# A small language model tower: scan tail with one decay buffer and an earlier output mix, and four other moves between engines and queues

**Trace summary.** The page is one execution under the profiler, slowest core; times in us unless marked ns, Lnnn a source line. Parts: engine busy times, 40 slices in busy tenths (PEclk is TensorE's granted clock), DMA queues, the critical chain, the costliest instruction groups (busy, mean ns, idle before and its releaser), DMA issues.

```text
span 5304.1 us, 70467 instructions
## 1 busy us (share of the span) xinstructions
PE 4404.3 (83%) x20850; PEld 1990.5 (38%) x20867; DVE 3954.0 (75%) x6729; ACT 2201.4 (42%) x2891; POOL 2275.2 (43%) x1517
## 2 busy tenths in 40 slices
PE   6888888788978888787887878878898788887985
PEld 3316342263413534154341633316333163422633
DVE  5797758877598775977669776797667977588774
ACT  1442355424453244532545325452254423554233
POOL 1593117731186312952139421493115931177311
PEclk7879898798977999788997889879898798987988
DMA  5340414413143312423134231441413403144131
GB/s 204 134 168 35 75 65 154 161 37 76 67 162 130 76 38 91 169 99 76 37 109 171 78 76 38 144 169 55 78 61 134 169 35 75 65 154 161 35 78 68
DMA packets 188484, 531.28 MB, mean 100 GB/s; under 512 B 23119, under 2 KB 67507, under 8 KB 180595
## 3 DMA queue, kind: packets, MB, share of 16 engines
q1 hardware_dynamic: 179658, 502.16, 30.3%
q0 software_dynamic: 8368, 23.73, 1.4%
HBM read 457.91 MB, written 67.11 MB: 99 GB/s over the span
## 4 chain that ended last, share of the span: by engine, by line
PE 38%; DVE 25%; issue 19%; POOL 5%; ACT 5%; DMA 4%; DVEq 3%; SPq 1%; POOLq 0%; ACTq 0%
DVE buf_scan L1864 6%; DVE part_max L2001 5%; PE ps L1505 5%; PE ps L1446 4%; PE ps L1487 3%; POOL buf_scan L792 2%; PE ps L1350 2%; PE ps L1414 2%; PE ps L1176 2%; PE ps L1372 2%; PE ps L1244 2%; DVE buf_du L1888 2%; PE ps L1198 2%; PE ps L1264 2%; PE ps L1289 2%
## 5 line engine op out<-in xcount | busy, mean ns | idle before, releaser
L792 POOL TENSOR_TENSOR buf_scan<-buf_scan,buf_decay 128x1024 f32<-128x1024 f32 x512 | 1195.5, 2356 | 153.8 <-DVE buf_scan L1864 153.8
L2001 DVE TENSOR_REDUCE part_max<-ps 128x1 f32<-128x512 f32 (+3 forms) x1216 | 730.8, 655 | 246.1 <-PE ps L1449 174.0
L1077 ACT ACTIVATE buf_decay<-ps 128x1024 f32<-128x1024 f32 (+2 forms) x640 | 594.2, 938 | 678.1 <-PE ps L1487 675.3
L993 ACT ACTIVATE ps<-buf_delta,neg_a 128x1024 f32<-128x1024 f32 x512 | 572.5, 1118 | 678.4 <-DVE buf_scan L1864 674.8
L1264 PE MATMUL ps<-buf_scan,ident 64*64 64x512 f32 x4096 | 756.9, 822 | 34.5 <-POOL buf_scan L792 32.9
L835 POOL TENSOR_SCALAR_AFFINE_SELECT buf_decay<-buf_decay 128x256 f32<-128x256 f32 (+1 forms) x384 | 186.9, 490 | 1251.9 <-ACT buf_decay L1077 1250.5
L1254 PE MATMUL ps<-w_v,pick_state 96*128 96x512 bf16 x1024 | 415.7, 498 | 332.5 <-DVE xT L1845 174.2
L1864 DVE TENSOR_TENSOR_SCAN buf_scan<-ps,xT 128x1024 f32<-128x1024 f32 x256 | 580.5, 2277 | 25.2 <-ACT ps L993 25.2
L1864 DVE TENSOR_TENSOR_SCAN buf_scan<-ps,xn 128x1024 f32<-128x1024 f32 x256 | 581.0, 2277 | 16.6 <-ACT ps L993 16.2
L1254 PEld LDWEIGHTS ps<-w_v,pick_state 96*128 96x128 bf16 x1024 | 68.5, 104 | 924.7 <-DVE xn L1845 372.5
L801 POOL TENSOR_TENSOR buf_du<-buf_du,g 128x512 f32<-128x512 f32 x128 | 162.0, 1266 | 508.1 <-DVE buf_du L1888 508.1
(11 more groups left out here) (266 smaller groups left out, 7387.1 us busy)
## 6 DMA issues: line engine op xcount, KB each, us to landing
buf_decay<-c_rows_dram SPq DMA_DIRECT2D x512, 512.0 KB, 3.8
qk_parts<-buf_delta SPq DMA_DIRECT2D x32, 768.0 KB, 4.9
buf_u<-qk_parts SPq DMA_DIRECT2D x192, 128.0 KB, 5.9
buf_decay<-sorted_h_dram SPq DMA_DIRECT2D x27, 640.0 KB, 5.8
sorted_out_dram<-buf_scan SPq DMA_DIRECT2D x27, 640.0 KB, 3.3
w_stream<-in_w_moe SPq DMA_DIRECT2D x8, 2048.0 KB, 9.6
w_stream<-w_sorted SPq DMA_DIRECT2D x8, 2048.0 KB, 7.6
buf_y<-in_c_trig SPq DMA_DIRECT2D x8, 2048.0 KB, 9.0
```

The costliest lines, as they stand in the source:

```text
L792: nc.gpsimd.tensor_tensor(scan[:, k % RING, :], scan[:, k % RING, :], c_rows[:, k % RING, :], ALU.mult).then_inc(read_out.sem, 1)
L993: nc.scalar.activation(decay[decay_slot(k)], delta[:, c, :], ACT.Exp, scale=neg_a[:, n, c:c + 1]).then_inc(decay_ready.sem, 1)
L1077: nc.scalar.activation(probs_view(n % PROBS, cols, heads), heads_view(2 + 2 * (n % SLOTS), cols, heads), ACT.Exp, scale=float(DH) ** -0.5) ...
L2001: nc.vector.tensor_reduce(part_max[:, i, s0 // HALF, heads[0]:heads[-1] + 1], raw_view(bank, cols, heads), AX_X, ALU.max)\
```

**Old kernel.**

| | before |
|---|---|
| median of 3 runs | 5310.65 us (5308.01 to 5314.05) |
| profiled execution | 5305.8 us, span 5304.1 us |
| granted TensorE clock, mean | 0.857 |
| PE busy | 4404.3 us (83%) |
| DVE busy | 3954.0 us (75%) |
| ACT busy | 2201.4 us (42%) |
| POOL busy | 2275.2 us (43%) |
| chain that ended last | PE 38%, DVE 25%, issue 19%, POOL 5%, ACT 5%, DMA 4% |

**Reference program.**

```python
def _L0_attn_ref(...):                      # selective scan, 512 channels x 16 states
    ...
    def step(h, inp):
        d_, b_, c_, u_ = inp
        dA = jnp.exp(d_[..., None] * A)
        h = dA * h + (d_ * u_)[..., None] * b_[:, None, :]
        y = jnp.einsum('ben,bn->be', h, c_)
        return (h, y)
    ...
    y = ys.transpose(1, 0, 2) + u * Dskip
    return jnp.einsum('ble,de->bld', y, out_w) + out_b

def _L0_ffn_ref(...):                       # 4 experts, top 2
    gate_scores = xf @ gate_W + gate_b
    topk_scores, topk_idx = jax.lax.top_k(gate_scores, K_TOP)
    weights = jax.nn.softmax(topk_scores, axis=-1)
    ...
    out = jnp.sum(weights[..., None] * exp_out, axis=1)
    return (out + xf).reshape(B, N, D)

def _L1_attn_ref(x, W_qkv, W_o):            # 16 heads of 16, rotary, causal
    ...
    att = jnp.einsum('bhtd,bhsd->bhts', q, k) / math.sqrt(DH)
    att = att + mask
    w = jax.nn.softmax(att, axis=-1)
    y = jnp.einsum('bhts,bhsd->bhtd', w, v)
    ...
```

**Change tried.** Five things are joined.

- Scan tail: the last four tiles (60 to 63) use only the first decay buffer, and each decay waits for the scan before it. The second buffer's banks (4 and 5) then hold the mix sums of the last four of the eight token tiles; the products of chunks 0, 1 and 2 for them are issued one chunk at a time after the additions of tiles 58, 59 and 60. The other half's products stay where they were.
- h + xn goes from VectorE to GpSimd.
- The gate's bias is laid over all partitions and added by VectorE where it copied the scores; the one-row matmuls are gone.
- The parts of the first two row groups are stored one by one as each is made, and the first quad's pieces are placed part by part; groups 2 and 3 as before.
- The copy of the values goes from VectorE's queue to ScalarE's.

```diff
+LAST_SINGLE = TILES_IN_SCAN - 4
 def decay_slot(k):
-    return 0 if k < SINGLE else k % 2
+    return k % 2 if SINGLE <= k < LAST_SINGLE else 0
...
+        def mix_bank(p):
+            return p if p < 2 else p + 2
...
-        gate_b = sb("gate_b", [1, NE])
+        gate_b = sb("gate_b", [P, NE])
...
# SyncE
+            def save_part(b, n, t):
+                made = (part_high, part_mid, part_low)[t]
+                sp.wait_ge(made.sem, made.at(b, n + 1))
+                alone(sp)
+                sp.dma_start(qk_dram[n, t], parts[:, n, t, :]).then_inc(part_out[n][t].sem, 16)
+
+            def place_part(b, r, t):
+                sp.wait_ge(part_out[r][t].sem, part_out[r][t].at(b, 16))
+                alone(sp)
+                for m, part in enumerate((Q_PARTS, K_PARTS)[r]):
+                    if part == t:
+                        src = qk_dram[r, t].rearrange("(q j d) s -> q d j s", q=2, j=4)[0]
+                        sp.dma_start(stack[0][r][DH * m:DH * (m + 1), :, :], src).then_inc(placed[0].sem, 16)
...
-                for n in range(4):
+                for g in range(2):
+                    sp.wait_ge(placed[g].sem, placed[g].at(b, 0))
+                    alone(sp)
+                for t in range(SHIFT):
+                    save_part(b, 0, t)
+                save_part(b, 1, 0)
+                place_part(b, 0, 0)
+                save_part(b, 1, 1)
+                place_part(b, 0, 1)
+                save_part(b, 1, 2)
+                place_part(b, 1, 0)
+                place_part(b, 0, 2)
+                place_part(b, 1, 1)
+                place_part(b, 1, 2)
+                for n in range(2, 4):
...
-                    if n == 1:
-                        for r in range(2):
-                            sp.wait_ge(parts_out[r].sem, parts_out[r].at(b, 16))
-                        place_quad(b, 0)
...
# GpSimd, ahead of the experts
+                pool.wait_ge(ln_norm.sem, ln_norm.at(b, 2 * NT))
+                nc.gpsimd.tensor_tensor(h[:, :, :], h[:, :, :], xn[:, :, :], ALU.add).then_inc(xn_added.sem, 1)
...
# ScalarE
-                        act.wait_ge(scan_ready.sem, scan_ready.at(b, k if k < SINGLE else k - 1))
+                        act.wait_ge(scan_ready.sem, scan_ready.at(b, k - 1 if SINGLE <= k < LAST_SINGLE else k))
...
+                act.wait_ge(v_mm.sem, v_mm.at(b, 1))
+                act.wait_ge(att_set.sem, att_set.at(b, 1))
+                nc.scalar.activation(
+                    v_ext[:, :, 0:HEADS * (DH + 1)].rearrange("p i (h d) -> p i h d", h=HEADS)[:, :, :, 0:DH],
+                    ps[:, 0:4, :].rearrange("p k (r h d) -> p (k r) h d", r=2, h=HEADS),
+                    ACT.Copy).then_inc(v_ready.sem, 1)
                 act.wait_ge(part_low.sem, part_low.at(b, 4))
...
# TensorE
+                    if k == LAST_SINGLE:
+                        pe.wait_ge(scan_ready.sem, scan_ready.at(b, LAST_SINGLE))
+                        pe.wait_ge(y_out.sem, y_out.at(b, EC - 1))
+                        alone(pe)
+                        mix_bias(range(2, 4))
+                    if k >= LAST_SINGLE and k - LAST_SINGLE < EC - 1:
+                        mix(k - LAST_SINGLE, range(NT // 2, NT))
                     if k == TILES_IN_SCAN - 2:
                         wait_b_used(pe, b, TILES_IN_SCAN - 1)
-                        pe.wait_ge(y_out.sem, y_out.at(b, EC - 1))
                         alone(pe)
                         mix_bias(range(2))
                         for e in range(EC - 1):
                             mix(e, range(NT // 2))
-                        pe.wait_ge(scan_ready.sem, scan_ready.at(b, TILES_IN_SCAN - 1))
-                        alone(pe)
-                        mix_bias(range(2, 4))
-                        for e in range(EC - 1):
-                            mix(e, range(NT // 2, NT))
...
                             for c in range(DC):
-                                mm(ps[:, 4, i * NE:(i + 1) * NE], xT[:, c, span(i)], gate_w[:, c, :],
-                                   start=(c == 0), stop=False)
-                            last = mm(ps[:, 4, i * NE:(i + 1) * NE], ones_row[:, :], gate_b[:, :],
-                                      start=False, stop=True)
+                                last = mm(ps[:, 4, i * NE:(i + 1) * NE], xT[:, c, span(i)], gate_w[:, c, :],
+                                          start=(c == 0), stop=(c == DC - 1))
...
# VectorE
-                tt(all_h, all_h, all_xn, ALU.add)
                 expert_stage(0)
                 expert_stage(1)
 
                 dve.wait_ge(gate_mm.sem, gate_mm.at(b, 1))
-                nc.vector.tensor_copy(scores4[:, :, :], ps[:, 4, 0:NT * NE].rearrange("p (i e) -> p i e", e=NE))
+                tt(scores4[:, :, :], ps[:, 4, 0:NT * NE].rearrange("p (i e) -> p i e", e=NE),
+                   gate_b[:, :].unsqueeze(1).to_broadcast([P, NT, NE]), ALU.add)
...
-                for k, unit in enumerate(FIRST):
+                for unit in FIRST:
                     side_unit(*unit)
-                    if k == VALUES:
-                        keep_values()
```

More of the change, by code:

```diff
@@ L171 @@
 SCALE_AT = 8
-VALUES = 8
 FIRST = [("raw", 0, k) for k in range(RAW)] + [("rows", 0, 0)] + [("raw", 1, k) for k in range(EARLY)]
@@ L201, in build @@
         mask_cols = sb("mask_cols", [P, P], BF16)
-        ones_row = sb("ones_row", [1, P])
         ones_bf = sb("ones_bf", [BIAS_ROWS, P], BF16)
@@ L491, in build @@
         be_mm = signal("be_mm", NT // 2)
+        xn_added = signal("xn_added", 1)
         be_added = signal("be_added", NT // 2)
@@ L518, in build @@
         part_low = signal("part_low", 4)
-        parts_out = [signal(f"parts_out{n}", 16, start=1) for n in range(4)]
+        part_out = [[signal(f"part_out{n}{t}", 16, start=1) for t in range(SHIFT)] for n in range(2)]
+        parts_out = {n: signal(f"parts_out{n}", 16, start=1) for n in (2, 3)}
         v_ready = signal("v_ready", 1)
@@ L551, in build @@
             (pick_state, a["c_pick_state"].bitcast(BF16)), (out_w, a["out_w"]), (out_w_turned, a["out_w_turned"]),
-            (gate_w, a["gate_w"]), (gate_b, a["gate_b"]), (g1, a["g1"]), (be1, a["be1"]),
+            (gate_w, a["gate_w"]), (gate_b, a["gate_b"].partition_broadcast(P)), (g1, a["g1"]), (be1, a["be1"]),
             (g2, a["g2"].partition_broadcast(P)), (be2, a["be2"]), (w_o, a["w_o"]),
@@ L723, in _ @@
             for s in (scan_ready, read_out, y_added, drive_pooled, h_ready, early_w_in,
-                      qk_turned, *parts_out, *placed):
+                      qk_turned, *part_out[0], *part_out[1], *parts_out.values(), *placed):
                 pool.sem_inc(s.sem, s.start)
@@ L728, in _ @@
             pool.memset(xT[:, :, S + 1:S + 2], 0.0).then_inc(preset.sem, 1)
-            pool.memset(ones_row[:, :], 1.0).then_inc(preset.sem, 1)
+            pool.memset(top[:, :], 0.0).then_inc(preset.sem, 1)
             pool.memset(ones_bf[:, :], 1.0).then_inc(preset.sem, 1)
@@ L820, in _ @@
                     if n >= 2:
-                        pool.wait_ge(parts_out[n - 2].sem, parts_out[n - 2].at(b, 16))
+                        pool.wait_ge(part_out[n - 2][2].sem, part_out[n - 2][2].at(b, 16))
                     nc.gpsimd.tensor_tensor(parts[:, n % 2, 2, :], plain[:, n % 2, :], parts[:, n % 2, 1, :],
@@ L1063, in _ @@
                     if n >= 2:
-                        act.wait_ge(parts_out[n - 2].sem, parts_out[n - 2].at(b, 16))
+                        act.wait_ge(part_out[n - 2][0].sem, part_out[n - 2][0].at(b, 16))
+                        act.wait_ge(part_out[n - 2][1].sem, part_out[n - 2][1].at(b, 16))
                     nc.scalar.activation(parts[:, n % 2, 0, :], plain[:, n % 2, :], ACT.Copy)\
@@ L1282, in mix_bias @@
                     for p in pairs:
-                        mm(ps[:, p, :], ones_bf[:, :],
+                        mm(ps[:, mix_bank(p), :], ones_bf[:, :],
                            bias[:, 2 * NE, :].unsqueeze(1).to_broadcast([BIAS_ROWS, 2, D]), start=True, stop=False)
@@ L1288, in mix @@
                     for i in tiles:
-                        last = mm(tile_bank(i), y[:, e, i * P:(i + 1) * P],
+                        last = mm(ps[:, mix_bank(i // 2), (i % 2) * D:(i % 2 + 1) * D], y[:, e, i * P:(i + 1) * P],
                                   (out_w if i < NT // NH else out_w_turned)[:, e, :], start=False,
@@ L1869, in add @@
                         dve.wait_ge(made.sem, made.at(b, p + 1))
-                        tt(all_h[:, p * HALF:(p + 1) * HALF], all_h[:, p * HALF:(p + 1) * HALF], ps[:, p, :], ALU.add)
+                        tt(all_h[:, p * HALF:(p + 1) * HALF], all_h[:, p * HALF:(p + 1) * HALF],
+                           ps[:, mix_bank(p), :], ALU.add)
                     return add
@@ L1916, in expert_stage @@
                         normalise(1, s, z2, out_norm)
-                all_xn = xn[:, :, :].rearrange("p i n -> p (i n)")
-                dve.drain()
-                tt(all_h, all_h, all_xn, ALU.add)
```

(3 more changed lines are left out.)

**Forecast.** TensorE was to pace the scan end, VectorE the row maxima. Gains of 0.5, 2.8 and 8.1 us made 11.4 us an image, 91 us in all, less some 8 us: 5227 us, between 5200 and 5266.

**After the run.** Faster: a run takes 1.5% less time than it did.

| | before | after |
|---|---|---|
| median | 5309.33 us (5298.22 to 5314.05, 4 runs) | 5228.3 us (5215.56 to 5233.16, 4 runs) |
| ratio | | 0.9847, 95% interval 0.9823 to 0.987 |
| span of the profiled execution | 5304.1 us | 5226.0 us |
| granted TensorE clock, mean | 0.857 | 0.859 |

A forecast was written before the change was run, and what follows sets the result against it.

The forecast's parts named there:

- The wait for the first stacks: Attention, after the value products: TensorE's idle 5.88 us was to go whole as parts leave and are placed one by one.
- the landing forecast: Attention: the last small placement, issued near 3110 us, should land by about 3116 us, before TensorE finishes the values at 3117.66.
- The copy of the values: Attention, row maxima paced by VectorE: moving the 2.28 us copy to an otherwise unoccupied ScalarE takes it off VectorE's queue.
- The gate's bias: Start of the experts: dropping eight times two bias matmuls with weight loads, 0.29 to 0.50 us a tile, gains about 2.8 us.
- The tail: End of the scan: output mix products moved forward fill TensorE's idle 0.67 us and no more, gaining 0.5 us per image.
- The part about the scans: Scan end: one decay buffer ends the last scan about 3.3 us later, its last GpSimd product still before TensorE needs it.
- h + xn: Before the gate's scores: moving this addition from VectorE to GpSimd gives nothing, as VectorE waited 2.74 us for TensorE anyway.
- The sum: Whole kernel: 11.4 us an image, 91 us in all, less some 8 us, giving 5227 us.
- the 8 us taken off: Whole kernel: some 8 us deducted from the 91 us for a lower granted clock and a landing later than TensorE's end.

**Why the total came out as predicted, and which of its steps were wrong.**

The main cause of the 81 us is the attention part. With the parts stored and placed one by one and the copy of the values moved to ScalarE, and nothing else changed, the kernel went from 5300.5 to 5236.1 us, 64 us, ratio 0.9873: TensorE's wait for the first stacks went from 6.8 to 0.5 us per sequence, and the row maxima from 24.0 to 21.7 us.

**The wait for the first stacks (it was to go whole, 5.9 us per sequence): right, with the landing forecast too early.** In the kernel before, all three parts of a row group left in one transfer, only after the last part was made, and the twelve placements began at 3110 us, when both groups were stored; TensorE had ended the values at 3117.66 us and then stood idle 5.88 us in the sequence read (6.8 us from the last value product to the first maximum, mean of eight). With the attention part alone that stretch fell to 0.48 us. The last placement was to land about 1.7 us ahead of TensorE's end and lands within 0.1 us of it (3079.84 against 3079.77 us), 7.27 us after its issue where some 6 us were counted. The step held with nothing to spare: over the eight sequences of the changed kernel the stretch took 0.48 to 0.78 us, and 0.48 us is its length where TensorE does not wait. The Trainium skill says in "DMA: Bandwidth & Descriptors", under "Rules for kernel authors", to issue a transfer early and wait for it late, so that its fixed cost overlaps with compute; this case's trace agrees, as the same twelve placements, issued while the q and k products still run (the last at 3072.57 us, the value products start at 3072.70 us), leave TensorE a wait of 0.1 us.

**The copy of the values (2.28 us): right to the digit.** The stretch of the 38 maxima fell from 24.02 to 21.74 us in every kernel that had the move. VectorE paced that stretch, and the copy stood in the middle of its queue. ScalarE's 1.86 us for it lengthened neither that stretch nor the one ahead of it. After both, 0.4 to 0.7 us come back before the first score product for the exponentials, which the sum did not have; no run here tells what they come from.

**The gate's bias (2.8 us): right in kind, wrong in size twice.** The stage fell by 4.66 us, not 2.8. The forecast priced the bias products by their weight loads, 0.29 us a tile at full clock and 0.50 us at half, and put VectorE's 4.67 us of waiting down to them, which were for all of the gate's products. Per tile of the gate, TensorE's step went from 0.85 us (0.61 us of products and the rest for the bias row) to 0.45 us at full clock, which is 3.2 us for eight tiles; in the sequence read the last two tiles had run at half clock before, at 1.4 us each, and the shorter gate ran at full clock to its end. But in the kernel with this change alone the total fell by only 16 us, 2.0 us per sequence, as the experts got 0.8 us longer and the q, k and value products 1.5 us. The granted clock shows why: before, it was 0.77 over the gate's stage and 0.98 over the experts; with the change alone it was 1.00 over the gate's stage and, in six of the eight sequences, 0.96 over the experts (80.0 to 80.1 us), in the other two 1.00 (77.1 us). The prediction left out that the half-clock time escaped in one stage can fall on the next.

**The tail (a gain of 0.5 us): wrong, and this is the step that failed.** The forecast took the idle 0.67 us of TensorE as something the moved products could fill, at the speed that these products had in their old place. They did fill it, but in the changed kernel the first eight ran in part at half clock, 2.94 us instead of the 1.8 us that eight of them had taken in a row of 24, and each group of eight standing alone takes 2.0 us at full clock. With the tail part alone TensorE's last addition came 0.6 us later. The larger cost lies further on: in that kernel the granted clock was 0.74 over the gate's stage (0.76 before, first sequence) and 0.94 over the experts (0.98 before), as it fell once more near their end, and they took 2.5 us more per sequence; the total was 27 us above the kernel before (ratio 1.0051, interval 1.0032 to 1.0071). Taking only the tail part out of the changed kernel gave 5206.5 us and ratio 0.9821 against 0.9847: by these ratios the joined change would be 14 us faster without it (their intervals, 0.9804 to 0.9838 and 0.9823 to 0.987, overlap a little, so this gain is likely and not certain; the passes of the two traces differ by 3.0 us). The part about the scans, that one decay buffer delays them without holding TensorE, was right: the last scan ends over 3 us later, and with the mix left in place TensorE's last addition moved by only 0.09 us.

That the experts' 2.5 us are the clock's is shown inside one kernel, that with a single decay buffer for the last four tiles and the mix in its old place: three of its eight sequences took the longer time, and in one read of each kind the same eight products took 2.90 us where the granted clock of the stretch was 0.84 and 1.89 us where it was 1.00. The Trainium skill, in "TensorE: Matmul & The Clock Gate" under "What's actually happening", has it that "the default state is throttled, and activity releases the throttle". This case agrees as far as that the falls stand near TensorE's waits, here 1.98 us for ScalarE in every late step of the experts; but the undisturbed pass has the same waits at clock 1.00, so which step gets the fall is not decided by the work there alone, and no run here fixed it.

**h + xn (nothing): right.** Put back on VectorE, the addition left the total at 5229.6 us and the pass at 631.9 us against 632.0 us, because VectorE then still waits 2.09 us for TensorE.

**The sum: close to the measured total in part by luck.** Predicted were 11.4 us per sequence, less 8 us in all for clock and landing, so 10.4 us; the medians differ by 81 us, 10.1 us per sequence, and a pass of the trace became 9.05 us shorter (641.06 to 632.01 us). Taken alone, the attention part shortened a pass by 7.8 us, the gate part by 2.0 us, and the tail part made it 2.6 us longer, 7.2 us together. So the total came out as forecast although the gate gave less in the end than the forecast had (2.0 against 2.8 us) and the tail cost 2.6 us where it should have gained 0.5: the 8 us taken off stood in for part of that, and the joined parts gave 1.9 us per pass more than they do singly. In medians the first two gain 64.4 and 16.3 us and the tail loses 27.2 us, 53 us together against the 81 us of the change. The same is seen without the tail: attention and gate alone gave 64.4 and 16.3 us, 81 us together, and all parts but the tail 94 us (5300.5 to 5206.5).

The traces show where most of this stands: the parts' effects on the granted clock do not add up. The q, k and value products took 39.4 to 39.6 us at a granted clock of 0.92 to 0.93 in all eight sequences with the gate part alone; with all parts but the tail two sequences took 39.6 us at 0.92, and six took 37.9 to 38.0 us at 0.96, as in the kernel before. That is 1.1 us per pass in the mean. The experts got 0.8 us longer with the gate alone and 2.5 us with the tail alone, but 2.2 us and not 3.3 us in the changed kernel, where five sequences took 81.4 to 81.5 us, two 80.2 us and one 78.6 us. What decides which stage and which sequence get the half-clock time stays open; no run fixed it.

**What to carry to other kernels.**

Where several parts of one operand are made one after another, store and place each as it is made, and look at which piece still lands last: the wait ends with that one. Count a move into another engine's idle gap at the clock and the group size that it will have there, not at those of its old place. Before a shift of work on TensorE is judged by its own stretch, read the granted clock and the length of the stages behind it in all passes, for here an end of the scan 0.6 us later went with 2.5 us more in the experts.

**What the runs showed of the hardware that was not expected.**

- Identical instructions in different passes differ in time by the granted clock: the experts took 77.1 us at 1.00 (two of eight passes with the gate part alone), 78.4 us at 0.98 (the kernel before, first pass), 80.1 us at 0.96 (the gate part alone, first pass) and 81.0 us at 0.94 (the tail part alone, all passes).
- Within one kernel, that with a single decay buffer for the last four scan tiles, the experts took 81.1 us in three of eight passes and 78.5 to 78.9 us in the others, while the stretch ahead of them took 33.9 to 34.0 us in the three and 33.6 to 34.2 us in the others.
- The fp32 gate products with four columns each cost about as much as their weight loads: 3.63 us for 32 records of TensorE, 3.75 us for their 32 weight loads. A one-row bias product of four columns cost 0.2 us per record at full clock, (0.85 - 0.45) / 2.
- Transfers of 128 KB issued close behind one another landed in turn: the last seven placements, issued from 3069.03 to 3072.57 us, landed 0.9 to 1.3 us apart, the last at 3079.84 us.
